# Orders of layer 0 and its border changed on four engines; layer 1's inverses of three groups laid out by transfers through memory

## What was changed

In layer 0 the second half of the queries and the first residual's product are evicted by ScalarE, GpSimd adds that residual, and clip masks are made behind the scaling. The last scaling is cut in two. The border's statistics, normalisations and projections have another order, and late queries (`Q1.2`) are projected in the border, not in pair 4. In layer 1 the inverses of groups 0 to 2 are written to memory in turned order by the sync engine's queue and read back with a broadcast over 32 partitions, for each head one transfer; groups 3 and 4 keep the old way.

```diff
...
+MASKED_AT = {0: 2, 2: 4, 3: 6, 4: 8, 5: 10, 6: 12, 7: 14}
...
     [("K0.first", 6, "act"), ("Q0.0", 7, "dve"), ("K0.rest", 4, "act"), ("V0.0", 7, "act"), ("K0.1", 7, "dve"),
-     ("V0.1", 6, "act"), ("Q0.1", 6, "dve"), ("BO", 6, "dve")]
-    + [("O0.0", 6, "dve"), ("O0.1", 4, "dve"), ("O0.2", 0, "dve"), ("T1.0", 6, "act"), ("O0.3", 3, "dve"), ("K1.0", 1, "act"),
+     ("V0.1", 6, "act"), ("Q0.1", 6, "act"), ("BO", 6, "dve")]
+    + [("O0.0", 6, "act"), ("O0.1", 4, "dve"), ("O0.2", 0, "dve"), ("T1.0", 6, "act"), ("O0.3", 3, "dve"), ("K1.0", 1, "act"),
        ("Q1.0", 2, "act"), ("V1.0", 5, "dve")]
-    + [("Q1.1", 6, "act"), ("T1.1", 7, "act"), ("T1.2", 4, "act"), ("K1.1", 7, "act"), ("K1.2", 4, "act"), ("V1.1", 7, "dve")]
+    + [("Q1.1", 6, "act"), ("T1.2", 4, "act"), ("T1.1", 7, "act"), ("K1.2", 4, "act"), ("K1.1", 7, "act"), ("Q1.2", 7, "act"),
+       ("V1.1", 7, "dve")]
...
-SPANS = {"K1.0": (0, 4), "K1.1": (4, 6), "K1.2": (6, 8), "Q1.0": (0, 1), "Q1.1": (1, 4), "V1.0": (0, 4), "V1.1": (4, 8)}
+SPANS = {"K1.0": (0, 4), "K1.1": (4, 6), "K1.2": (6, 8), "Q1.0": (0, 2), "Q1.1": (2, 4), "Q1.2": (4, 8), "V1.0": (0, 4), "V1.1": (4, 8)}
...
 turns(2 * p - 1)
-if p == 4:
-    slots.append(("Q1.2", "act"))
 for g, (_, end) in enumerate(GROUPS):
-    if p == 2 * end + 1 and g < 3:
-        slots.append((f"R{g}", "act"))
...
     out = nc.dram_tensor("out", (N, P), F32, kind="ExternalOutput").ap()
+    inverse_rows = [nc.dram_tensor(f"inverse_rows{g}", (2, HEADS, P), F32, kind="Internal").ap() for g in range(3)]
...
 eps_col = sb("eps_col", [P, 1])
-zeros = sb("zeros", [P, HALF], BF16)
+q0_bias = sb("q0_bias", [P, 1])
+warm_ones = nc.const_aps.tensor(1.0, [P, HALF], BF16)
...
 def slot_bank(name):
-    return bank(TURN_BANK + (SLOT_AT[name] + 2) % 3)
+    return bank(TURN_BANK + SLOT_AT[name] % 3)
...
-
-consts_made, zeros_made = sem("consts_made"), sem("zeros_made")
-q1_scaled, bo_folded = sem("q1_scaled"), sem("bo_folded")
+inverse_out, inverse_in = [sem(f"inverse_out{g}") for g in range(3)], [sem(f"inverse_in{g}") for g in range(3)]
+
+consts_made = sem("consts_made")
+q1_scaled, q0_scaled, out_added = sem("q1_scaled"), sem("q0_scaled"), sem("out_added")
...
-NORM_ORDER = [0, 1, 2, 4, 6, 3, 7, 5] + [2 * PARTS + g for g in range(len(GROUPS))]
+NORM_ORDER = [0, 1, 2, 4, 6, 5, 7, 3] + [2 * PARTS + g for g in range(len(GROUPS))]
...
     sp.wait_ge(taken["act"], taken_by("Q1.0"))
-    move_queries(0, 0, 1)
+    move_queries(0, 0, 2)
     sp.wait_ge(taken["act"], taken_by("Q1.1"))
-    move_queries(1, 1, 4)
-    sp.wait_ge(copied["act"], copied_by("Q1.2"))
+    move_queries(1, 2, 4)
+    sp.wait_ge(taken["act"], taken_by("Q1.2"))
     move_queries(2, 4, T)
-    for g, (t0, t1) in enumerate(GROUPS):
+    def spread_by_memory(g):
...
+
+        t0, t1 = GROUPS[g]
+        sp.wait_ge(l1_recip, 2 * g + 2)
+        sp.dma_start(inverse_rows[g].rearrange("t h p -> p (t h)"), inv_sum[:, HEADS * t0:HEADS * t1],
+                     allow_slow_non_contiguous=True).then_inc(inverse_out[g], DMA)
+        sp.wait_ge(inverse_out[g], DMA)
+        if g >= 2:
+            sp.wait_ge(l1_normed, g - 1)
+        for h in range(HEADS):
+            sp.dma_start(turned_inv[HD * h:HD * (h + 1), g % 2, :].rearrange("d (t p) -> d t p", p=P),
+                         inverse_rows[g][:, h, :][None, :, :].to_broadcast([HD, t1 - t0, P])).then_inc(inverse_in[g], DMA)
+
+    def store(g):
+        t0, t1 = GROUPS[g]
...
+
+    spread_by_memory(0)
+    spread_by_memory(1)
+    store(0)
+    spread_by_memory(2)
+    for g in range(1, len(GROUPS)):
+        store(g)
...
         bank_free(name)
-        if name == "V1.1":
-            pe.wait_ge(l1_masked, 2)
+        if name == "Q1.2":
+            pe.wait_ge(l1_masked, 1)
...
                 pe.matmul(target, scaled[:, (STEPS - 2) % SCALED, k * P:(k + 1) * P], w_t["O0"], start=False, stop=False)
-            pe.wait_ge(l0_scaled, STEPS)
             for k in range(4):
+                pe.wait_ge(l0_scaled, STEPS + k // 2)
...
     def other_half_scores():
-        taken_from("K1.2")
+        taken_from("K1.1")
...
             rows = slice(HD * r, HD * (r + 1))
-            mm = pe.matmul(bank(4 + r), q1[1][rows, 0:P], k1[rows, HALF:N], start=True, stop=True)
+            mm = pe.matmul(bank(4 + (r + 1) % 4), q1[1][rows, 0:P], k1[rows, HALF:N], start=True, stop=True)
...
             pe.wait_ge(half_masked, HEADS)
-            pe.wait_ge(q1_moved[1], 2 * DMA)
...
             pe.wait_ge(l1_masked, 2 * p)
+        if p == 4:
+            pe.wait_ge(q1_moved[1], 2 * DMA)
...
-            pe.wait_ge(l1_masked, (1, 3, 4)[n])
+            pe.wait_ge(l1_masked, n + 2)
...
-    def project_late_queries():
-        slot_free("Q1.2")
-        pe.matmul(slot_bank("Q1.2"), w_t["Q1"], x1_t[:, HALF:N], start=True, stop=True).then_inc(l1_turned, 1)
...
         name = f"R{g}"
-        pe.wait_ge(l1_spread, g + 1)
+        pe.wait_ge(l1_spread, g - 2)
...
-    pe.wait_ge(zeros_made, 1)
     for _ in range(WARM_UP):
-        pe.matmul(bank(0), zeros[:, 0:P], zeros[:, :], start=True, stop=True)
+        pe.matmul(bank(0), warm_ones[:, 0:P], warm_ones, start=True, stop=True)
...
     project1("Q1.1")
+    pe.wait_ge(l0_scaled, STEPS + 1)
+    fill("T1.2")
+    turn_x1(2)
...
     turn_x1(1)
-    pe.wait_ge(l0_scaled, STEPS)
-    fill("T1.2")
-    turn_x1(2)
+    taken_from("T1.2")
+    fill("K1.2")
+    project1("K1.2")
...
     project1("K1.1")
-    taken_from("T1.2")
-    fill("K1.2")
-    project1("K1.2")
...
     score1(2)
+    fill("Q1.2")
+    project1("Q1.2")
...
         turn(2 * p - 1)
-        if p == 4:
-            project_late_queries()
         for g, (_, end) in enumerate(GROUPS):
-            if p == 2 * end + 1 and g < 3:
-                turn_inverse(g)
...
 def _(dve):
-    def take_queries0(half):
-        name = f"Q0.{half}"
-        dve.wait_ge(filled, filled_by(name))
-        dve.tensor_scalar(q0[:, half * HALF:(half + 1) * HALF], bank_of(name), b_col["Q0"], Q0_SCALE, ALU.add, ALU.mult)\
+    def take_first_queries0():
+        dve.wait_ge(filled, filled_by("Q0.0"))
+        dve.tensor_scalar(q0[:, 0:HALF], bank_of("Q0.0"), b_col["Q0"], Q0_SCALE, ALU.add, ALU.mult)\
...
             dve.wait_ge(l0_added, added_by(s - SCALED))
-        dve.tensor_tensor(scaled_of(s), bank(mix_bank(s)), inverse[:, s % 2, :], ALU.mult).then_inc(l0_scaled, 1)
-
-    def add_residual0(part):
-        name = f"O0.{part}"
-        t0, t1 = tiles(part)
+
+        parts = 2 if s == STEPS - 1 else 1
+        for i in range(parts):
+            cols = slice(i * HALF // parts, (i + 1) * HALF // parts)
+            dve.tensor_tensor(scaled_of(s)[:, cols], bank(mix_bank(s))[:, cols], inverse[:, s % 2, cols], ALU.mult).then_inc(l0_scaled, 1)
+
+    def add_residual0():
+        t0, t1 = tiles(1)
         dve.wait_ge(inputs_biased, 4)
-        dve.wait_ge(filled, filled_by(name))
-        dve.tensor_tensor(y[:, t0:t1, :], bank_of(name)[:, 0:(t1 - t0) * P].rearrange("p (t f) -> p t f", f=P),
+        dve.wait_ge(filled, filled_by("O0.1"))
+        dve.tensor_tensor(y[:, t0:t1, :], bank_of("O0.1")[:, 0:(t1 - t0) * P].rearrange("p (t f) -> p t f", f=P),
...
     def first_stats(part):
-        dve.wait_ge(taken["dve"], taken_by(f"O0.{part}"))
+        if part == 0:
+            dve.wait_ge(out_added, 1)
+        else:
+            dve.wait_ge(taken["dve"], taken_by(f"O0.{part}"))
...
         dve.tensor_tensor_reduce(
-            out=stage[:, h, HALF:N], in0=bank(4 + (h + 2) % 4), in1=bias_mask[:, 0, HALF:N], scale=-1.0,
+            out=stage[:, h, HALF:N], in0=bank(4 + (h + 3) % 4), in1=bias_mask[:, 0, HALF:N], scale=-1.0,
...
         dve.wait_ge(l1_mixed, t1)
-        dve.wait_ge(copied["act"], copied_by(f"R{g}"))
+        if g < 3:
+            dve.wait_ge(inverse_in[g], HEADS * DMA)
+        else:
+            dve.wait_ge(copied["act"], copied_by(f"R{g}"))
...
-    dve.memset(zeros[:, :], 0.0).then_inc(zeros_made, 1)
...
     dve.tensor_scalar(b_col["Q1"], b_col["Q1"], SCALE, None, ALU.mult).then_inc(q1_scaled, 1)
-    take_queries0(0)
+    dve.tensor_scalar(q0_bias[:, :], b_col["Q0"], Q0_SCALE, None, ALU.mult).then_inc(q0_scaled, 1)
+    take_first_queries0()
...
             clip(2 * s)
-            if s == 6:
-                take_queries0(1)
...
                 fold_bias()
-            if s == 11:
-                add_residual0(0)
             clip(2 * s + 1)
-            if s % 2 == 0 and s < 6:
-                make_clip_masks(0, (s + 2) * HALF, 2 * HALF)
-            elif s % 2 == 0 and s + 2 < STEPS:
-                make_clip_masks(STEP[s + 2][0], (s + 2) * HALF, 2 * HALF)
...
             scale(s - 2)
+        if s in MASKED_AT:
+            first = MASKED_AT[s]
+            make_clip_masks(STEP[first][0], first * HALF, 2 * HALF)
...
         if s == 15:
-            add_residual0(1)
+            add_residual0()
...
     off_mean(3)
+    second_stats(2)
     affine(3)
+    second_stats(3)
     second_stats(1)
```

(66 more changed lines are left out.)

## What the kernel has to compute

```python
# layer 0: softmax inside each of 8 chunks of 128 keys, then the chunks are summed
scores = clip(einsum('bhnd,bhjcd->bhnjc', q, kc) / sqrt(32), -10, 10)
scores = where(mask == 0, -10, scores)
ctx = einsum('bhnjc,bhjcd->bhnd', softmax(scores, axis=-1), vc)
out = layernorm(ctx @ Wo.T + bo + x) * gamma + beta
x = layernorm(x + out)
# layer 1: plain masked softmax over 1024 keys
scores = where(adj == 0, -inf, q @ k.T / sqrt(32))
x = layernorm(x + softmax(scores) @ v @ wo.T + bo)
```

## The kernel as it stood

| | before |
|---|---|
| time, median of 3 runs | 154.62 us (154.5 to 156.0) |
| profiled execution, its own time | 155.07 us |
| its span, slowest core | 153.3 us (cores 151.6 to 153.3) |
| TensorE busy | 138.1 us (90%) |
| VectorE busy | 128.9 us (84%) |
| ScalarE busy | 116.4 us (76%) |
| GpSimd busy | 69.6 us (45%) |
| granted TensorE clock | 1.0 (one core 0.995) |

### One profiled run, no edit

How to read it: one execution, slowest core, us unless ns; L and a number is a source line. 1 busy time by engine, 2 the same in 40 slices (tenths; PEclk the granted TensorE clock), 3 DMA queues, 4 the chain that set the end, 5 groups by cost and what they waited for, 6 DMA issues and landing times. The chain is left out here.

```text
span 153.3 us, 4195 instructions; the slowest of 8 cores (151.6 to 153.3 us)
## 1 busy us (share of the span) xinstructions
PE 138.1 (90%) x1664; PEld 81.1 (53%) x1664; DVE 128.9 (84%) x246; ACT 116.4 (76%) x205; POOL 69.6 (45%) x62
## 2 busy tenths in 40 slices
PE   6686999999999979899859999799999999999990
PEld 2232132223354636577417666476766786767880
DVE  0378898999999999977979999949898998979952
ACT  3246999979896797976649889748699986998741
POOL 7700014567363899396799999900002100311210
PEclk9999999999999999999999999999999999999999
DMA  4999995299940000000110000300000100010011
GB/s 88 221 160 166 137 275 104 15 151 130 181 79 4 0 4 0 4 2 4 33 35 2 0 4 0 68 4 0 0 6 0 38 0 4 2 34 5 0 38 34
DMA packets 8467, 7.80 MB, mean 51 GB/s; under 512 B 2432, under 2 KB 6656, under 8 KB 8448
## 3 DMA queue, kind: packets, MB, share of 16 engines
q0 software_dynamic: 4976, 3.93, 20.2%
q1 hardware_dynamic: 3472, 3.61, 8.8%
HBM read 10.42 MB, written 0.52 MB: 71 GB/s over the span
## 5 line engine op out<-in xcount | busy, mean ns | idle before, releaser
L740 DVE SCALAR_TENSOR_TENSOR stage<-psum,clip_mask 128x1024 f32<-128x1024 f32 x32 | 37.8, 1215 | 3.8 <-PE psum L442 2.2
L992 ACT ACTIVATE ring<-stage 128x1024 f32<-128x1024 f32 x32 | 33.6, 1053 | 6.2 <-DVE stage L740 6.2
L1030 ACT ACTIVATE stage<-stage,row_max 128x1024 f32<-128x1024 f32 x32 | 36.5, 1149 | 2.1 <-DVE row_max L822 2.1
L832 DVE CUSTOM_DVE_ANT_0 stage<-psum,bias_mask 128x1024 f32<-128x1024 f32 x28 | 33.2, 1220 | 5.8 <-issue 5.3
L536 PEld LDWEIGHTS psum<-ident,stage 128*128 128x128 f32 x256 | 27.4, 140 | 14.1 <-ACT stage L1030 7.0
L536 PE MATMUL psum<-ident,stage 128*128 128x128 f32 x256 | 32.8, 278 | 1.7 <-ACT stage L1030 1.3
L1147 POOL TENSOR_TENSOR context_sum<-context_sum,scaled 128x512 f32<-128x512 f32 x11 | 14.2, 1287 | 30.4 <-DVE scaled L749 30.3
L1040 ACT ACTIVATE ring<-psum 128x512 f32<-128x512 f32 x32 | 17.3, 594 | 10.1 <-PE psum L536 10.1
L1181 POOL TENSOR_SCALAR bias_mask<-bias_mask 128x2048 bf16<-128x2048 bf16 x3 | 21.3, 7088 | 0.8 <-DVE x_tok L808 0.7
L844 DVE COPY ring<-psum 128x512 f32<-128x512 f32 x32 | 20.7, 683 | 0.0
L476 PE MATMUL psum<-ring,v_tok 128*32 128x128 f32 (+2 forms) x256 | 17.1, 385 | 2.4 <-DVE scaled L749 1.3
(11 more groups left out here) (111 smaller groups left out, 161.9 us busy)
## 6 DMA issues: line engine op xcount, KB each, us to landing
bias_mask<-adj POOLq DMA_DIRECT2D x1, 2048.0 KB, 17.5
clip_mask<-adj_t POOLq DMA_DIRECT2D x5, 256.0 KB, 11.9
c_in<-pack_c SPq DMA_DIRECT2D x1, 768.0 KB, 9.1
adj_int<-adj_t SPq DMA_DIRECT2D x1, 512.0 KB, 5.7
clip_mask<-adj_t POOLq DMA_DIRECT2D x1, 512.0 KB, 13.3
x_tok<-x SPq DMA_DIRECT2D x1, 512.0 KB, 12.6
a_in<-pack_a SPq DMA_DIRECT2D x1, 386.5 KB, 4.5
out<-y SPq DMA_DIRECT2D x3, 128.0 KB, 1.8
```

The costliest lines, as they stand in the source:

```text
L740: dve.scalar_tensor_tensor(out=stage[:, u % STAGE, :].rearrange("p (h n) -> p h n", h=2), in0=pair_banks(u), scalar=0.5, in1=mask_of(s)[:, ...
L832: dve.tensor_tensor_reduce(out=stage[:, u % STAGE, :], in0=psum[:, 2 * (u % 2):2 * (u % 2) + 2, :].rearrange("p b n -> p (b n)"), in1=bias ...
L992: act.activation(ring[:, u % (2 * RING), :], stage[:, u % STAGE, :], ACT.Exp, scale=EXP_SCALE0).then_inc(l0_exped, 1)
L1030: act.activation(stage[:, u % STAGE, :], stage[:, u % STAGE, :], ACT.Exp, bias=row_max[:, u:u + 1], scale=-1.0, accum_out=row_sum[:, u:u + ...
```

## Measured

New time over old: 1.305, so slower.

| | before | changed |
|---|---|---|
| time, median | 154.59 us (4 runs, 154.5 to 156.0) | 202.51 us (4 runs, 201.47 to 205.47) |
| ratio of the changed kernel to the one before | | 1.305 (95% interval 1.292 to 1.318) |
| profiled execution, its own time | 155.07 us | 201.55 us |
| its span, slowest core | 153.3 us | 199.7 us |
| VectorE busy | 128.9 us (84%) | 128.4 us (64%) |

The account below looks back on a forecast made before the run. VectorE was taken to nearly set layer 0's pace, a chain awaited by VectorE to limit the border, and TensorE to bound layer 1. Gains 1.5 + 0.9 + 2.5 - 0.6 = 4.3 us gave 150.3 us; no range was stated.

Parts of the forecast that it names:

- The trip's price: Layer 1, inverses through memory: 62 ns per packet, 1024 on 16 engines about 4 us, 8 to 10 with landing and issues.
- The named way to a slower kernel: Layer 1: single elements travel much slower, three trips each 3 us late, VectorE stands at the product; 158.7 us.
- The chance of 0.09 for a slower kernel: Whole kernel: chance 0.09 of being slower by over 1%, against 0.80 faster by over 1% and 0.11 within 1%.
- Layer 0, 1.5 us: Layer 0: VectorE nearly sets the pace; two evictions taken from it, 0.75 us each, save 1.5 us.
- the border's 0.9 us: Border: reordered statistics and earlier turned inputs shorten the chain VectorE awaits for 1.12 us; gain 0.9 us.
- the 2.4 us of the forecast: Layer 0 and border together: the forecast gains of 1.5 us and 0.9 us.
- this wait and its cause: Layer 1: TensorE's 1.13 us idle before the first group's transpose of inverses, caused by GpSimd's masks, goes away.
- Layer 1, 2.5 us: Layer 1: moved query projection, removed transposes and idleness save TensorE 3.3 us; busier VectorE may give back 0.8.
- The 0.6 us taken off for lateness: Layer 1: 0.6 us subtracted from the gain for small lateness of the trip, despite 9 us of room.
- all the gain projected before lateness, 4.9 us: Whole kernel: the gains 1.5, 0.9 and 2.5 us, without the 0.6 us taken off.

## Review

### Why the prediction was wrong

The main cause: the change writes each group's inverses to memory as 1,024 single elements of 4 bytes, side by side in 4 KB, and such a write took 18.4 to 21.0 us to end on the slowest core (9.0 to 21.0 us over all cores). With the same bytes written as 128 rows of 32 bytes it landed in 1.4 us, and the kernel took 151.12 us instead of 202.51. With the same elements written 64 bytes apart it landed in 3.9 to 4.9 us (151.45 us), and into SBUF in 2.3 us (150.22 us). So neither the number of descriptors nor the trip through memory is what costs, but writing single elements into memory side by side. VectorE stood 45.4 us at the product of contexts and inverses, of the 51.4 us that lie between 202.51 and 151.12. The rest was not taken apart; TensorE ran at half its clock behind the stops.

Point by point:

- **The trip's price was the failed step.** The prediction gave it as "1024 on 16 engines about 4 us, an estimate; with landing and five issues 8 to 10 us". It took the hardware queue's mean of 62 ns for a packet and asked how long the packets keep the DMA engines busy. That part was even too high: all packets of one write had moved within 1.5 us. What it left out is the time from the last packet to the reported end, some 17 us here on the slowest core, for which no row of the kernel before had anything like it, as none of its transfers wrote single elements.
- **The named way to a slower kernel had the right direction and too small a size.** It had each trip 3 us late, 9 us in all and 158.7 us. VectorE stood 45.4 us at the product. It also thought of VectorE alone. With the dense write kept, but no read waiting for it and nothing using it, the kernel still took 193.51 us: the reads behind it on the queue landed in 19.5 us instead of 2.0, so VectorE still stood 34.9 us for them, and ScalarE stood 9.45 us before a copy, more than 6 of them with its source ready. The chance of 0.09 for a slower kernel rested on that small size.
- **Layer 0, 1.5 us, came about as forecast; the border's 0.9 us came by less than half.** On the slowest cores VectorE's masks over the second half of the keys, behind the border, begin at 76.12 us instead of 78.53, just the 2.4 us of the forecast. That match is luck, as this core of the kernel before was 1.0 us behind the median of its eight cores. By the median of eight cores the last scaling of layer 0 ended 1.3 us earlier and those masks began 1.7 us earlier, so the border gave 0.4 us; in the kernels with the inverses by the old way and with rows of 32 bytes layer 0 gave 1.7 and 1.6 us, and the border again 0.4. The prediction took VectorE alone to set layer 0's pace; in the same stretch TensorE was busy 52.07 us to VectorE's 52.05. No run made the two evictions' move alone, so their part of the 1.5 us is not shown.
- **That gain does not last by itself.** With all new orders and the inverses by the old way the kernel took 154.78 us, the same as before. TensorE came to the first turned inverse earlier than GpSimd, which was still making masks, and waited 2.01 us instead of 1.13; behind that wait its granted clock was about half for some 4 us on five of eight cores, which cost them 1.5 us. Cores without the drop spanned 151.1 us in the median, with it 152.6, and the kernel before 152.3. The prediction named this wait and its cause, GpSimd's masks, as something that the trip would remove, but not what the clock does behind it.
- **Layer 1, 2.5 us, was nearly right where the trip is cheap.** With rows of 32 bytes the span of the slowest core shrank from 153.3 to 148.8 us, 4.5 us: 2.25 us until those masks (76.28 us on that core) and 2.25 us after them; by the median of eight cores it was 4.25 us, 1.95 and 2.3. TensorE was then busy without a gap where it had waited for the inverse, at the full clock. The 0.6 us taken off for lateness was not needed, as VectorE did not wait for a transfer. The measured time fell by 3.5 us, to 151.12; all the gain projected before lateness, 4.9 us, would have been 149.7 us.

"DMA: Bandwidth & Descriptors" of the Trainium skill says in "Rules for kernel authors" that a strided, non-contiguous last dimension lowers to one descriptor per element and should be rearranged. The trace agrees on the count, with 1,040 packets for 1,024 elements. The same page's "Specifications" puts the least transfer for line rate at 512 bytes, with read-modify-write below it. The runs are finer here: writes of 32 bytes in a row landed in 1.4 us and single elements 64 bytes apart in 3.9, both far below that size; only the dense single elements took 9 to 21.

What stays open: why the dense write is slow, and by which path it stops the other engines. On the slowest core ScalarE resumed as the first write ended, and no packet of any queue, instruction fetches included, moved between 101 and 113 us; that is what a blocked path for instructions would look like. But with nothing waiting for the write ScalarE resumed at 110.6 us, and the next instruction fetch moved only behind 114 us; no run tested it. How near neighbours must be is not known between 4 and 64 bytes: two rows of 32 bytes share 64 bytes too, and were cheap. Nor does a run separate the distance from the area, 4 KB against 64 KB, or show what one core alone would meet, as all eight wrote at once; that the same write took 9.0 us on one core and 21.0 us on another is not explained.

### What to carry to other kernels

Ask of a small transfer not how many packets it has but where its pieces land: single elements written side by side into memory cost 9 to 21 us for 4 KB with eight cores writing, against 1.4 us as rows and at most 4.9 us spread out. Write rows, or leave 64 bytes from one single element to the next (the least distance that was run), and look at the time from the last packet to the landing before such a transfer goes into a loop. A gain on one engine that then meets another which is still busy (here TensorE, and GpSimd's masks) is cut at that wait to what the other has gained, and a wait of TensorE can cost again in its clock, so follow a gain to there before adding it to the sum. And compare the same stage on several cores: the slowest core of one execution was 1.0 us behind the others' median, which made a gain look larger.

### What the runs showed of the hardware

- A write of 1,024 elements of 4 bytes, all eight cores writing: 9.0 to 21.0 us dense in memory (18.4 to 21.0 on the slowest core), 2.4 to 4.9 us at 64 or 512 bytes of distance, 2.3 us into SBUF, with 1,040 packets each time. As 128 rows of 32 bytes: 1.4 us.
- While a dense write is under way, transfers behind it on the queue land late (19.5 us instead of 2.0), and engines that wait for nothing of it stop: TensorE 6.77 us inside a group of scores, ScalarE 9.45 and 12.02 us before copies whose source came within the first 3 us.
- With all orders new and the inverses by the old way, TensorE waited 2.01 us, and behind that the granted clock was 0.56 and 0.58 over two windows of 2 us. The wait was 2.0 us on all eight cores; the clock fell on five. A wait of 1.1 us at the same place in the kernel before was followed by no drop.
- Behind a stop of TensorE the granted clock fell from 1.0 to 0.5, its lower level of 1.2 GHz; this window of the changed kernel lies behind the first write, and the work of TensorE that follows runs at half speed:

```profile
115.00:120.00 5.00, 2.40 (x22) 1.74 (x25) 2.55 (x4) 0.95 (x1) 0.00 (x0) 0.50 0.07 21
```
